# A wait for the gather three back in the three graph streams of a two-layer GNN kernel

### What is the reference?

```python
e = leaky(a_s[src] + a_d[dst])
e_exp = jnp.exp(e - segment_max(e, dst)[dst])
alpha = e_exp / segment_sum(e_exp, dst)[dst]
out = segment_sum(h[src] * alpha[:, :, None], dst, num_segments=N)
```

### What was edited?

From the fourth gather that a stream issues itself, GpSimd waits ahead of gather n until gather n - 3 has landed, where it waited until gather n - 10 had. The first three gathers of each stream keep the old wait. Nothing else differs: the places, the semaphores, the wait on slot_mm and the gathers themselves are the same.

```diff
@@ -983,7 +983,9 @@
                 n = L.u0 + u
                 if u >= 48 and u % 2 == 0:
                     e.wait_ge(slot_mm, L.s0 + (u - 48) // 2 + 1)
-                if n >= 10:
+                if u >= begun + 3:
+                    e.wait_ge(row_in[(n - 3) % 10], 16 * ((n - 3) // 10 + 1))
+                elif n >= 10:
                     e.wait_ge(row_in[n % 10], 16 * (n // 10))
                 e.indirect_dma_start(out=GV[:, u % 48, :], out_offset=None, in_=D_row[L.i],
                                      in_offset=bass.IndirectOffsetOnAxis(ap=SRCI[:, u:u + 1], axis=0)).then_inc(row_in[n % 10], 16)
```

### What did one profiled run look like?

How to read it: one execution, slowest core, us unless ns; L and a number is a source line. 1 busy time by engine, 2 the same in 40 slices (tenths; PEclk the granted TensorE clock), 3 DMA queues, 4 the chain that set the end, 5 groups by cost and what they waited for, 6 DMA issues and landing times.

```text
span 5782.8 us, 74758 instructions
## 1 busy us (share of the span) xinstructions
PE 4098.4 (71%) x17795; PEld 2853.7 (49%) x17795; DVE 3460.3 (60%) x10715; ACT 2749.9 (48%) x5933; POOL 3313.0 (57%) x3443
## 2 busy tenths in 40 slices
PE   1997766766662697867778877646655565797998
PEld 1655544544442585555666655434444444333665
DVE  4367766666677536867777777745555555622111
ACT  0455766666661233578888887522222222243222
POOL 0113777777765744377777777377777777211222
PEclk9998778787785698979888898877777778898999
DMA  3196555555542344244444445344444444210110
GB/s 98 60 228 155 144 140 142 140 139 139 139 110 71 113 123 118 80 133 134 131 131 132 131 133 137 96 129 130 128 129 129 129 128 130 69 44 27 37 32 27
DMA packets 347487, 660.25 MB, mean 114 GB/s; under 512 B 78834, under 2 KB 196608, under 8 KB 346664
## 3 DMA queue, kind: packets, MB, share of 16 engines
q0 software_dynamic: 156336, 433.90, 28.1%
q1 hardware_dynamic: 190732, 221.57, 13.7%
HBM read 541.11 MB, written 115.45 MB: 114 GB/s over the span
## 4 chain that ended last, share of the span: by engine, by line
PE 24%; issue 14%; POOL 12%; DVE 10%; ACT 5%; DMA 4%; DVEq 1%; POOLq 0%; SPq 0%; ACTq 0%
POOL AR L988 8%; PE ps L1212 6%; PE ps L2590 3%; PE ps L2571 3%; DMA AR<-D_z,SRCI 3%; PE ps L2279 3%; PE ps L2067 2%; POOL AR L1666 2%; POOL D_sx L1656 1%; PE ps L2291 1%; PE ps L1174 1%; DVE AR L1102 1%; ACT AR L1259 1%; DVE AR L1075 1%; PE ps L2056 1%
## 5 line engine op out<-in xcount | busy, mean ns | idle before, releaser
L988 POOL DMA_INDIRECT AR<-D_z,SRCI x1856 | 1802.0, 971 | 712.7 <-issue 511.1
L1212 PE MATMUL ps<-AR 128*128 128x264 f32 (+2 forms) x5568 | 1772.0, 473 | 208.4 <-DVE AR L1075 70.6
L1212 PEld LDWEIGHTS ps<-AR 128*128 128x128 f32 x5568 | 1246.9, 235 | 521.9 <-issue 158.5
L988 POOL DMA_INDIRECT AR<-D_h,SRCI x904 | 869.8, 962 | 277.3 <-issue 239.4
L1102 DVE TENSOR_TENSOR AR<-ps,AR 128x264 f32 (+2 forms) x1392 | 587.9, 422 | 163.7 <-DVE AR L1102 128.0
L1259 ACT ACTIVATE AR<-iota_n,NREL 128x128 f32<-128x128 f32 x1856 | 587.2, 389 | 11.2 <-PE ps L1212 7.6
L1080 DVE TENSOR_TENSOR AR<-AR,ps 128x1024 f32<-128x1024 f32 x464 | 558.3, 1203 | 0.0
L1182 PE MATMUL ps<-ident,AR 128*128 128x128 f32 (+2 forms) x174 | 60.5, 348 | 641.6 <-DVE AR L1023 641.6
L1021 DVE TENSOR_TENSOR AR<-AR 128x128 f32<-128x128 f32 (+2 forms) x174 | 49.1, 282 | 775.6 <-SPq L969 773.8
L1276 ACT ACTIVATE AR<-ps 128x128 f32<-128x128 f32 (+2 forms) x174 | 46.6, 268 | 840.9 <-PE ps L1182 835.8
L1272 ACT ACTIVATE AR<-AR,ones 128x1024 bf16<-128x1024 bf16 x348 | 399.5, 1148 | 11.3
(11 more groups left out here) (442 smaller groups left out, 7556.2 us busy)
## 6 DMA issues: line engine op xcount, KB each, us to landing
AR<-D_rel SPq DMA_DIRECT2D x348, 256.0 KB
D_sx<-AR SPq DMA_DIRECT2D x8, 6370.0 KB
AR<-D_z,SRCI POOLq DMA_INDIRECT x1856
AR<-D_h,SRCI POOLq DMA_INDIRECT x928
D_y<-AR SPq DMA_DIRECT2D x106, 128.0 KB, 1.7
AR<-in_L_ffn_Wd SPq DMA_DIRECT2D x8, 1024.0 KB, 12.5
AR<-D_mask SPq DMA_DIRECT2D x58, 128.0 KB
D_h<-AR SPq DMA_DIRECT2D x49, 132.0 KB, 1.7
```

The lines of the kernel that those rows point to most:

```text
L988: e.indirect_dma_start(out=GV[:, u % 48, :], out_offset=None, in_=D_row[L.i], in_offset=bass.IndirectOffsetOnAxis(ap=SRCI[:, u:u + 1], axi ...
L1212: t = e.matmul(banks[n % 3][:, 0:YW], Sr[:, u % 8, :], GV[:, u % 48, L.GW - YW:L.GW], start=(i == 0), stop=(i == 1))
```

### How fast was the old version?

| | |
|---|---|
| time, median of 3 runs | 5803.43 us (5798.62 to 5806.67) |
| profiled execution | 5784.77 us, span 5782.8 us |
| mean granted TensorE clock | 0.847 |
| busy, share of the span | PE 71%, VectorE 60%, GpSimd 57%, ScalarE 48% |
| gathers of stream 1, L988 | 904, starts from 559.3 to 1704.5 us |
| gathers of streams 2 and 3, L988 | 1856, starts from 2442.4 to 4948.8 us; stream 3 alone from 3749.7 us |
| DMA share in 4000 to 4500 us | 0.48, 129 GB/s |

### Faster or slower?

The edit cost 4.8% of the run time.

| | before | after |
|---|---|---|
| time, median of 8 runs | 5796.84 us (5790.0 to 5806.67) | 6074.47 us (6067.8 to 6081.03) |
| span of the profiled execution | 5782.8 us | 6088.6 us |
| stream 1: last start less first start, 904 gathers | 1145.2 us, 1.268 apart | 1250.9 us, 1.385 apart |
| stream 2, 928 gathers | 1195.9 us, 1.290 | 1289.2 us, 1.391 |
| stream 3, 928 gathers | 1199.1 us, 1.294 | 1302.0 us, 1.405 |

The kernel is slower by 277.6 us, ratio 1.0478 (95% interval 1.0466 to 1.0489). The profiled spans differ by 305.8 us, of which the three streams hold 105.7 + 93.3 + 102.9 = 301.9 us.

What follows compares the result with a forecast made beforehand. The prediction took GpSimd, starting a gather every 1.25 us, to pace the three streams. About 380 us from starts 1.42 us apart plus some tens of us, on 5803 us, gave 6210 us, 8 times in 10 between 6080 and 6370.

Steps and rivals of the forecast that it cites:

- one landing time for all: Gathers of all three streams: each lands about 4.07 us after its start, so the new waits pace every start.
- case for no change: GpSimd's new waits: with landings at 2.79 us all are in time, kernel stays at 5803 us; chance within 0.2% 0.06.
- from a landing to the next start: On GpSimd, 0.19 us from a landing to its next gather start, so three gathers leave per 4.26 us.
- The sum: Gather starts 1.42 us apart in the three streams add 139, 122 and 119 us, together about 380 us.
- some tens of us: Slow gathers and landings delayed by other transfers, no longer hidden by seven more gathers in flight: some tens of us, estimated.
- some of the delay would run beside the waits for matmuls: In stretches where slot_mm held GpSimd, some of the delay runs beside that wait, against the loss; no size given.

### Why the kernel got slower, and where the prediction missed

The prediction was 6210 us, in a range from 6080 to 6370; the time is 6074 us, just below it. The direction was right, and so was what bounds the kernel: GpSimd starts a gather every 1.25 us, VectorE waits for the rows, and what holds GpSimd lengthens the kernel. The loss was overestimated by half, 413 us for 278, from a wrong account of how landings hold GpSimd.

**The main cause.** A wait three gathers back allows a landing 3 x 1.25 = 3.75 us after the gather's start, less what GpSimd needs to start after a wait that really held it. Ordinary landings take 2.7 to 2.8 us and fit. Of the gathers that are in flight close to SyncE's two 256 KB broadcasts of destination rows (D_rel), once per group of 16 gathers, many take 3.5 to 5 us, at times more, and do not fit; GpSimd then stands still and the time is never regained, since it sets the pace. In the trace after the change 349 gathers were held by a landing, for 282 us beyond the usual gap; 300 of these, 254 us, waited for a gather that had a D_rel load issued between 3 us ahead of its start and its landing, as 43% of all gathers have. With the wait three back kept and these loads cut from 128 to 16 partitions (the other partitions keep old rows, so the edge weights are no longer right) the kernel took 5870.7 us, 76.7 us above the kernel before and not 277.6; the same cut with the wait ten back changed nothing (5792.0 against 5794.0 us). With 64 partitions it was 137.1 us. So 201 of the 278 us are the D_rel loads met by too few gathers in flight. The late landings were there before as well, 22% above 3.5 us, and 4% with the loads cut; seven more gathers in flight hid them. The Trainium skill ("Trainium Kernel Development and Optimization", Key Constraints) says that DMAs issued from SyncE, ScalarE and GpSimd run on the same 16 DMA engines and interleave; this case's runs agree. The order in which one engine serves them, in whole packets per queue by the Trainium skill ("DMA: Bandwidth & Descriptors", Queues, rings and completion order), is not shown by a run here.

**The failed step: one landing time for all.** The prediction took 4.05 to 4.07 us as the landing of every gather, so that landings would pace every start. It read this from two landings: stream 3's last, and one in mid stream that started at 4581.91. The second is a delayed one, which the trace of before could have told: SyncE issued its D_rel loads at 4582.09, beside it.

```profile
4582.09 2.54 SPq L952 DMA_DIRECT2D AR<-D_rel  x2
```

The stream's last gather has no such load near it and took 4.03 us before and 4.08 us after (the last ones of streams 1 and 2 took 4.1 and 4.2 us before); why is open, and it was taken for typical. The figure that the prediction named and set aside, 2.79 us, is the ordinary one: the median is 2.8 us before and after, and with a wait two back it was 2.8 us and the longest 5.5. The prediction's case for no change, that with 2.79 us every landing is in time, was wrong too, since it forgot the delayed ones.

**The mis-sized term: from a landing to the next start.** It was taken as 0.19 us, from a place where GpSimd was not held at all and landing and start only fell together: the landing of the gather begun at 4581.91 ended a wait of GpSimd's sequencer that belongs to the gather ten further on, which starts at 4594.96. Where the wait really held, the start came 0.74 us behind the landing (0.02 + 0.02 + 0.70) for a gather that has its wait for the landing in an instruction of its own, and 0.26 us behind it for one that carries the wait itself; they take turns. With 2.79 us this makes 3.53 and 3.05 us, so ordinary landings leave a margin of 0.2 and 0.7 us in 3.75, and not the half microsecond short that was forecast.

**The sum.** One start every 1.42 us was forecast in all streams; measured were 1.385, 1.391 and 1.405 us on average. That is near, but by luck and another road: 1.25 us for most gathers and some two holds per group of 16, of 0.8 to 1.0 us on average. The forecast's 380 us for the streams stands against 302 us in the profiled spans. The further "some tens of us" for landings delayed by other transfers were put on top of a loss in every gather, which is not there; such landings are most of the loss themselves. That some of the delay would run beside the waits for matmuls was right and small: holds that are neither landings nor the pauses told below fell from 31 to 7 us.

**The wait distance.** Two back: 7402 us. Three: 6074 us. Four: 5822.6 us, 28.6 us above before. Ten: 5794 us. Two back is below the ordinary landing (3.53 us needed, 2.50 allowed) and pays on nearly every pair; three is above it but below the delayed ones; four covers most of these.

**What stays open.** Of the 278 us, 77 us remain with the D_rel loads at 32 KB each, and cutting the mask loads as well changed nothing (5866.9 us). The trace of the run with D_rel cut splits them, and no run tests either part. 35 us are 24 pauses of GpSimd, 104 gathers apart, at the same gathers in every run with a wait two or three back. The landing that such a gather waits for had come 1.7 us or more before it started, and before the change the same gathers show the usual 0.30 us. Before the change GpSimd's sequencer is done at 4586.00 us with a wait for the gather that starts at 4594.96, some 9 us ahead; with three back it cannot be so far ahead. That would hide the pauses before and uncover them after, which is argued and not shown, and what the pauses are is open. The prediction has no term for them. Another 63 us are 128 holds by landings; the sum of the two is above 77 us, as other holds got shorter by 16 us. 108 of the 128 start 1 to 5 us behind a packet of the instruction queues, where a random moment has one in 27% of cases. With the wait ten back and D_rel cut, away from the D_rel loads, 32% of the gathers beside such a packet and 0.6% of those without one landed later than 3.01 us. So these packets go with late landings in all three streams, but no run takes them away.

### What carries over to other kernels?

A wait on an earlier DMA costs nothing only if the slowest landings of the stretch fit in it, not the typical one: read landings by where they stand against other transfers, and do not take one figure for all. Count in what the engine needs to start again after a wait that holds it, from a place where it was really held, and for each form of the wait that the program has (0.74 and 0.26 us here). In a stream paced by the issuing engine, each gather in flight beyond the typical need is what absorbs the bursts of other queues, and seems to hide pauses of the engine's own sequencer as well; here the step from three to four was worth 9 tenths of the loss.

### What did the runs show of the hardware that was not expected?

GpSimd starts an indirect DMA 0.30 us after the end of the one before when nothing holds it, and when a landing held it, 0.74 us after the landing where the wait is an instruction of its own and 0.26 us where the gather carries it (221 and 119 cases after the change). Two 256 KB loads issued by SyncE make the landings of gathers of some 130 KB, issued by GpSimd, late: in the trace of before, of the gathers that start from 3.5 us before to 2.5 us behind the issue of such a load 506 of 1144 took over 3.5 us, of the others 62 of 1468, and with the loads at 32 KB 57 of 1110 and 48 of 1455. Packets of the instruction queues do the like on a smaller scale, by the counts above. The same 256 KB loads with ten gathers in flight cost the kernel nothing that can be measured (ratio 1.0 between the kernels with and without them, 0.9989 to 1.001). The Trainium skill ("DMA: Bandwidth & Descriptors", Anatomy of one DMA) fits a DMA from GpSimd by 2.0 us and its bytes over 436 GB/s, an estimate of 2.3 us for 128 rows of 260 floats; the trace has 2.8 us from the start of GpSimd's instruction, 0.95 us of which is that instruction itself, and goes before the estimate.
